# A two-layer ViT tower on one core: a bias load moved, a table load moved, four banks for one turn, and the last two expert tiles summed on TensorE

## The chip, the cores and the metric

The kernel runs on one core of a Trainium2 chip. The metric is the device time of one execution in microseconds (us), the median of several runs. The profile is one execution of the same program, recorded by the hardware profiler.

## What is computed

The input is two images of 5 x 128 x 128; in all there are 512 tokens of width 256, in float32. The reference runs five steps:

```python
h = patch_embed(x)                 # 8x8 patches @ W, then layernorm with gamma
h += attention_16_heads(norm(h))   # key and query projections, softmax, projection out
h += moe_64(norm(h))               # 64 experts, top 8, width 192, and one shared expert
h += gated_attention(norm(h))      # silu(x@Wqk), silu(x@Wv), four chunks of 128, causal, relative bias
# last FFN: 8 experts, top 2, width 1024
topk_values, topk_indices = top_k(x @ router_w.T, 2);  w = softmax(topk_values)
h1 = gelu(x @ w1[e].T + b1[e]);  y = h1 @ w2[e].T + b2[e]
h += sum over the two experts e of w[e] * y[e]
```

Here x is the normalised h. The change touches the fourth and the fifth step, and the place where the fourth begins.

## The kernel before

Tokens lie in NT = 4 tiles of 128 (a token on each partition). Five engines each run a list of their own; semaphores join them. Every list is written by hand, in the order in which its engine runs it: SyncE (SP) issues most loads and stores, GpSimd (POOL) issues the gathers, scatters and expert weight loads, ScalarE (ACT) does activations and issues some loads, TensorE (PE) multiplies and turns (transposes), VectorE (DVE) does the rest.

**The start.** SP loads inputs and weights, fills y0 (the 4 MB array in DRAM that receives the rows of the 64 experts) with zeros (L400), and then loads 18 experts' weights ahead (`load_expert`, L390); the others come as slots of the ring fall free. During the first attention ACT sends a bias table to DRAM and back (L572 to L574), and waits between the two, ahead of its third square root (`roots(3)`, L575).

**The end of the 64 experts.** SP takes the scattered rows of y0 back, 8 loads of 0.5 MB (L412). PE adds four of a token's eight rows by products with diagonal matrices (`combine`, L894); DVE adds the other four (`half_weighted`, L1264) and the product (`combined`, L1269), two rows to a half. ACT builds the 16 diagonals (L619), waits for `s_res`, issues the 1 MB load of the last FFN's output bias `b2_bc` (L621), and waits for the variances with the square root (`roots(4)`, L533). `keep_clock` (L668) is two products of 128 x 512 that nobody reads.

**The second attention.** Each normalised tile (DVE, `normed`, L1031) is turned by PE (`turn`, L665, through `turn1`) into bank `i % 2`, and copied out by ACT (`rows_turned`, L540). PE makes z (L916) and v (L922) of it. ACT runs silu on z (L626); DVE makes q and k of z (L1302) and adds v's bias (L1305); ACT runs silu on v (L628), then on the next tile's z. Square root, silu, exp and gelu each sit in a table of ACT that must be loaded when the function changes (ACT_TABLE_LOAD). Before the last FFN the rows are turned once more into banks 4 and 5, with the router's products (L942) between the turns.

**The last FFN.** The 1024 (token, expert) pairs are sorted by expert into TILES1 = 15 tiles of 128 rows, each expert's rows padded to whole tiles. `row1` holds for each place of a tile its row of y1, twice the token plus which of its two experts (8192 for an empty place), and `tok1` the token. For each tile j POOL gathers the rows (L477), loads w1 and w2 of its expert (L483, L489, rings of 3), and scatters the result to y1 in DRAM (`scatter1`, L494). PE turns the rows (L964), multiplies by w1 (`first_mm`, L976) and w2 (`second_mm`, L986); ACT runs gelu (L652); DVE copies the turned rows (L1397) and adds the bias of the output (`copy_y1`, L1410). After all 15 scatters have landed (L416) SP loads y1 back into `acc_in1` (L418), DVE adds each token's two rows by their gates `ww` (L1427, in the order `finals`), and SP stores the four tiles of h (L421). L127 is what ends each engine's list.

Of the kernel before, what the change touches and what calls it, by code (L numbers as in the profile page):

```python
# [15 lines left out]
P = 128  # L16
# [32 lines left out]
E1, K1, F1 = 8, 2, 1024  # L49
KF = F1 // P  # L50
TILES1 = (K1 * T + E1 * (P - 1)) // P
CB = 16
# [63 lines left out]
def vit_tower(nc, x_in, tok_w, gamma, consts, counters, buckets, w_in, bq_in, bk_in, bv_in, w_out, b_out,  # L116
# [6 lines left out]
    y1 = nc.dram_tensor("y1", (T * K1, D), F32).ap()  # L123
    listed = nc.dram_tensor("listed", (WIDE,), F32).ap()
    bias_rows = nc.dram_tensor("bias_rows", (P, 2 * P), F32).ap()

    with ExitStack() as ctx:  # L127
        def sb(name, shape, dt=F32):
            return ctx.enter_context(nc.sbuf_tensor(name, shape, dt))
# [27 lines left out]
        r1_sb = sb("r1_sb", [P, KD * E1])  # L157
        z_cols = sb("z_cols", [P, 5])
        b1_sb = sb("b1_sb", [P, E1 * KF])
        bias1 = sb("bias1", [P, P])  # L160
# [122 lines left out]
        yb1 = at(3328, 2, D)  # L283
        acc_in1 = at(0, NT, K1, D)

# [13 lines left out]
            log1_mm nm1_ready ex1_done mask1_ready pos1_mm hot1_ready disp1_mm  # L299
            w_rows_ready slots1_ready rows1_to_ready g_xT g_xTs g_h1 g_gelu g_y g_ysb g_b1 final_ready  # L300
            dve_chain""".split()
# [10 lines left out]
         log1_mm, nm1_ready, ex1_done, mask1_ready, pos1_mm, hot1_ready, disp1_mm,  # L312
         w_rows_ready, slots1_ready, rows1_to_ready, g_xT, g_xTs, g_h1, g_gelu, g_y, g_ysb, g_b1, final_ready,
         dve_chain) = s.values()
# [35 lines left out]

        finals = [(i + m, k) for i in range(0, NT, 2) for k in range(K1) for m in range(2)]

# [20 lines left out]
        def _(sp):  # L373
# [25 lines left out]
            sp.wait_ge(zero_set, 1)  # L399
            sp.dma_start(y0.rearrange("(c p) d -> p c d", p=P), spread(zeros, 1, T * K0 // P)).then_inc(zero_out, 16)  # L400
            sp.dma_start(listed[T * K0:WIDE].rearrange("(p c) -> p c", p=1), zeros[0:1, 0:P]).then_inc(zero_out, 16)
            for e in range(E0):
# [12 lines left out]
            for u in range(2):  # L415
                sp.wait_ge(g_out[u], 16 * ((TILES1 + 1 - u) // 2))  # L416
            for i in range(NT):
                sp.dma_start(acc_in1[:, i, :, :], y1[i * P * K1:(i + 1) * P * K1, :].rearrange("(p k) d -> p k d", k=K1)).then_inc(take_in[i], 16)  # L418
            for i in range(NT):
                sp.wait_ge(final_ready, finals.index((i, K1 - 1)) + 1)  # L420
                sp.dma_start(out[tile(i), :], h[:, i, :]).then_inc(fin_out, 16)  # L421
# [4 lines left out]
        def _(pool_e):  # L426
# [30 lines left out]
            pool_e.wait_ge(listed_out, 16)  # L457
            pool_e.wait_ge(zero_out, 16 * 2)
            pool_e.wait_ge(first_ready, 1)
# [9 lines left out]
            for e in range(CHUNKS - XG, E0):  # L469
                scatter(e)  # L470

            w1_rows, w2_rows = (w.rearrange("e p f -> (e p) f") for w in (w1, w2))
# [35 lines left out]
            gather1(4)  # L508
            pool_e.wait_ge(rows1_to_ready, 1)
            for j in range(TILES1):  # L510
                if j + 5 < TILES1:
                    gather1(j + 5)
                if j + 3 < TILES1:
                    load_w1(j + 3)
                if j + 2 < TILES1:
                    load_w2(j + 2)
                if j:
                    scatter1(j - 1)
            scatter1(TILES1 - 1)

        @block.scalar
        def _(act):
# [94 lines left out]
            for i in range(NT):  # L617
                for n, k in enumerate(BY_TENSOR):
                    nc.scalar.activation(diag(i, n), ident, ACT.Copy, scale=wt8[:, i, k:k + 1]).then_inc(diag_ready, 1)  # L619
            act.wait_ge(s_res, NT)  # L620
            act.dma_start(b2_bc, b2.partition_broadcast(P)).then_inc(b2_in, 16)  # L621
            roots(4, all_tiles)
            rows_turned(3, lambda i: i % 2)
# [10 lines left out]
            roots(5, all_tiles)  # L634
            rows_turned(4, lambda i: 4 + i % 2)
            act.wait_ge(nm1_ready, 1)
# [4 lines left out]
            act.dma_start(rows1.rearrange("(i p) d -> p i d", p=P), a[:, :, :]).then_inc(rows1_out, 16)  # L641


            def gelu(j, par):
# [15 lines left out]
        def _(pe):  # L660
# [274 lines left out]
            attend(NT - 1)  # L935
            turn1(4, 0, 4)
            for i in range(NT):
                if i + 1 < NT:
                    turn1(4, i + 1, 5 - i % 2)
                pe.wait_ge(T_sb, 4 * NT + i + 1)  # L940
                for k in range(KD):
                    ins = nc.tensor.matmul(ps[7][:, i * E1:(i + 1) * E1], aT[:, k, tile(i)],  # L942
                                           r1_sb[:, k * E1:(k + 1) * E1], start=(k == 0), stop=(k == KD - 1))
# [45 lines left out]

            keep_clock(6)  # L990
            turn_x1(0, 0)
            first_mm(0, 0)
            turn_x1(1, 1)
            for j in range(1, TILES1):
# [3 lines left out]
                second_mm(j - 1, (j - 1) % 2)  # L998
            second_mm(TILES1 - 1, (TILES1 - 1) % 2)

        @block.vector
        def _(dve):
# [8 lines left out]
            V = nc.vector  # L1011
            V.memset(zeros, 0.0).then_inc(zero_set, 1)
            V.memset(rel_sb[BUCKETS:BUCKETS + 1, :], 1.0).then_inc(zero_set, 1)

# [136 lines left out]
            link(V.tensor_scalar(place_row[:, :], place[:, :], P - 1, None, ALU.bitwise_and))  # L1151
            dve.wait_ge(zero_out, 16 * 2)
            V.tensor_tensor(one_chunk.rearrange("p i k c -> p (i k) c"), spread(con[:, C_ROW128:C_ROW128 + CHUNKS], 1, NT * K0),
# [223 lines left out]

            dve.wait_ge(ex1_done, NT)
            link(V.reciprocal(ww[:, :, 3:4], ww[:, :, K1:K1 + 1]))
            link(V.tensor_tensor(ww[:, :, 0:K1], ww[:, :, 0:K1], ww[:, :, 3:4].broadcast_to([P, NT, K1]), ALU.mult))  # L1380
# [3 lines left out]
            dve.wait_ge(slots1_ready, 1)  # L1384
            empty_nowhere(row1[:, :], row1_f, row1_g).then_inc(rows1_to_ready, 1)


            dve.wait_ge(slots1_ready, 1)
            dve.wait_ge(b2_in, 16)
            def expert_of(j):  # L1390
                return dve.value_load(tile_e[0:1, j:j + 1], min_val=0, max_val=E1 - 1)
# [13 lines left out]
            def copy_y1(j, par):  # L1405
                e = expert_of(j)
                dve.wait_ge(g_y, j + 1)
                if j >= 2:
                    dve.wait_ge(g_out[par], 16 * (j // 2))
                V.scalar_tensor_tensor(yb1[:, par, :], ps[4 + par][:, 0:D], 1.0, ptr(b2_bc, e * D, D),  # L1410
                                       ALU.mult, ALU.add).then_inc(g_ysb, 1)
# [5 lines left out]
            for j in range(1, TILES1):  # L1417
# [55 lines left out]
```

## Time and profile before

| | us |
|---|---|
| median of 3 runs | 440.18 (438.96 to 440.19) |
| the profiled execution | 438.42 |
| its span | 436.6 |
| PE busy | 381.9 (87%) |
| DVE busy | 209.2 (48%) |
| ACT busy | 163.1 (37%) |
| POOL busy | 170.2 (39%) |
| mean granted clock of TensorE | 0.917 |

The span runs from the first instruction to the last; the execution's own time is 1.82 us longer. Starts in all views are counted from the span's start. A float32 product leaves two records of PE in the trace, so that x32 are 16 products. A bracket behind a row is the time in which the engine stood idle before it, and what ended that. PEclk is the clock that the throttle granted, as a share of 2.4 GHz; it takes two values, 1.00 and 0.50 (2.4 and 1.2 GHz). Four stretches matter here: the end of the 64 experts (252 to 270 us), the second attention (270 to 291), the router of the last FFN (291 to 312), and the last FFN with its tail (312 to 436.6).

### The profile page before, as it was taken

The numbers are of one execution on the slowest core, as the hardware profiler recorded it, in microseconds if no ns is written. First come the engines' busy times: TensorE is split into PE (matmuls) and PEld (weight loads), VectorE is DVE, ScalarE is ACT, GpSimd is POOL, SyncE is SP. The second block draws the span as 40 slices with busy tenths as digits, with TensorE's granted clock in tenths as the row PEclk, the third lists the DMA queues.
The fourth block names the chain that finished last, engine by engine and source line by source line (L and its number), as shares of the span: only waits on it lengthen the run. The fifth ranks groups of instructions, "written<-read, shape, count | busy, mean of one in ns | idle before, by whom it ended". The sixth has DMA issues, their size and how long they took to land.

```text
span 436.6 us, 7606 instructions
## 1 busy us (share of the span) xinstructions
PE 381.9 (87%) x2372; PEld 332.0 (76%) x2372; DVE 209.2 (48%) x621; ACT 163.1 (37%) x555; POOL 170.2 (39%) x173
## 2 busy tenths in 40 slices
PE   8399988589999999999999967774699999999980
PEld 7258875469989889999999835643499999999970
DVE  1976985945677885444444438566011111010103
ACT  1159993533232233333333341622053232324220
POOL 4230000067777775444444400000766464644110
PEclk9599998869999999999999998855599999999996
DMA  7999992027999999999701184001799999998404
GB/s 239 372 326 271 266 264 79 1 59 223 306 299 292 289 307 304 294 295 307 210 30 34 36 317 163 2 1 48 245 359 420 392 342 295 338 324 297 158 0 145
DMA packets 45924, 97.69 MB, mean 224 GB/s; under 512 B 8980, under 2 KB 28403, under 8 KB 41918
## 3 DMA queue, kind: packets, MB, share of 16 engines
q1 hardware_dynamic: 32802, 50.68, 39.4%
q0 software_dynamic: 10736, 43.49, 28.9%
q10 hardware_dynamic: 2348, 3.05, 2.0%
q8 instruction: 20, 0.33, 0.3%
q14 instruction: 18, 0.15, 0.1%
HBM read 86.01 MB, written 16.27 MB: 234 GB/s over the span
## 4 chain that ended last, share of the span: by engine, by line
PE 76%; DVE 10%; DMA 6%; issue 3%; ACT 3%; POOL 1%; SPq 0%; DVEq 0%; POOLq 0%
PE bank L759 20%; PE bank L976 13%; PE bank L765 12%; PE bank L986 12%; PE bank L730 6%; DMA wall<-y 2%; PE bank L694 2%; PE bank L665 2%; PE bank L828 2%; PE bank L899 1%; PE bank L676 1%; DVE pool L1156 1%; DMA wall<-rows,tok 1%; PE bank L713 1%; ACT bank L568 1%
## 5 line engine op out<-in xcount | busy, mean ns | idle before, releaser
L759 PE MATMUL bank<-xTs_all,wall 128*128 (+1 forms) x768 | 97.1, 276 | 0.8 <-issue 0.7
L759 PEld LDWEIGHTS bank<-xTs_all,wall 128*128 128x128 f32 x768 | 93.6, 192 | 4.4 <-issue 2.7
L450 POOL DMA_INDIRECT y<-yb,row x64 | 64.5, 1007 | 52.1 <-DVE yb L1211 44.4
L765 PE MATMUL bank<-wall,hid 128*128 128x256 f32 x256 | 65.7, 380 | 0.4 <-DVE yb L1211 0.4
L445 POOL DMA_INDIRECT pool<-rows,tok x32 | 32.7, 1022 | 73.4 <-DVE tok L1180 63.9
L652 ACT ACTIVATE pool<-bank,b1j 128x128 f32<-128x128 f32 x120 | 34.2, 369 | 66.1 <-PE bank L976 66.1
L976 PE MATMUL bank<-pool,wall 128*128 128x128 f32 x480 | 58.0, 281 | 1.0 <-DVE pool L1397 1.0
L976 PEld LDWEIGHTS bank<-pool,wall 128*128 128x128 f32 x480 | 56.6, 197 | 1.6 <-issue 1.6
L590 ACT ACTIVATE pool<-bank 64x128 f32<-64x128 f32 x68 | 18.3, 269 | 105.1 <-PE bank L759 105.1
L986 PE MATMUL bank<-wall,pool 128*128 128x256 f32 x240 | 54.1, 379 | 0.0
L1410 DVE SCALAR_TENSOR_TENSOR pool<-bank,pool 128x256 f32<-128x256 f32 x15 | 6.4, 424 | 90.3 <-PE bank L986 90.3
L986 PEld LDWEIGHTS bank<-wall,pool 128*128 128x128 f32 x240 | 44.5, 190 | 5.5
L1163 DVE TENSOR_TENSOR hid<-bank,pool 128x128 f32<-128x128 f32 x68 | 19.8, 291 | 59.4 <-ACT pool L592 57.6
L765 PEld LDWEIGHTS bank<-wall,hid 128*128 128x128 f32 x256 | 43.8, 191 | 4.1 <-DVE hid L1164 0.8
L483 POOL DMA_INDIRECT wall<-w,w_row x15 | 15.0, 1003 | 62.6 <-DVE tok L1180 56.0
L730 PE MATMUL bank<-pool,xTs_all 128*128 128x256 f32 x128 | 29.4, 380 | 0.0
L568 ACT ACTIVATE bank<-bank,pool 128x256 f32<-128x256 f32 x64 | 29.0, 497 | 1.0 <-DVE pool L1105 0.9
L1211 DVE COPY yb<-bank 128x256 f32<-128x256 f32 x64 | 27.1, 424 | 2.9 <-PE bank L765 1.0
L489 POOL DMA_INDIRECT wall<-w,w_row x15 | 14.9, 995 | 31.4 <-DVE pool L1410 30.5
L730 PEld LDWEIGHTS bank<-pool,xTs_all 128*128 128x128 f32 x128 | 24.0, 190 | 3.4 <-issue 0.3
L1105 DVE TENSOR_REDUCE pool<-bank 128x2 f32<-128x512 f32 x32 | 21.8, 688 | 4.9 <-PE bank L730 4.1
L494 POOL DMA_INDIRECT y<-pool,row x15 | 15.3, 1020 | 17.7 <-DVE pool L1410 14.0
(217 smaller groups left out, 466.2 us busy)
## 6 DMA issues: line engine op xcount, KB each, us to landing
wall<-gate_up SPq DMA_DIRECT2D x64, 384.0 KB
wall<-down SPq DMA_DIRECT2D x64, 96.0 KB
y<-pool SPq DMA_DIRECT2D x1, 4096.0 KB
wall<-down SPq DMA_DIRECT2D x64, 64.0 KB
pool<-y SPq DMA_DIRECT2D x6, 512.0 KB, 10.7
wall<-down SPq DMA_DIRECT2D x64, 32.0 KB
rows<-a ACTq DMA_DIRECT2D x2, 512.0 KB, 2.9
y<-yb,row POOLq DMA_INDIRECT x64, 6.4
```

The lines of the kernel that those rows point to most:

```text
L445: pool_e.indirect_dma_start(xg[:, c % XG, :], None, rows0, bass.IndirectOffsetOnAxis(tok0[:, c:c + 1], 0), bounds_check=T - 1, oob_is_err= ...
L450: pool_e.indirect_dma_start(y0, bass.IndirectOffsetOnAxis(row0[:, e:e + 1], 0), yb[:, e % YB, :], None, bounds_check=T * K0 - 1, oob_is_er ...
L568: nc.scalar.activation(scores, scores, ACT.Exp, bias=nmx[:, n:n + 1], accum_out=esum[:, n:n + 1]).then_inc(exp_done, 1)
L652: ins = nc.scalar.activation(hT1[:, par, f, :], ps[2 * par + n][:, tile(q)], ACT.Gelu, bias=b1j[:, par, f:f + 1])
L730: ins = nc.tensor.matmul(ps[bank][:, par * SEQ:(par + 1) * SEQ], q_one[:, 8 * c + hd + par, tile(i)], kT[:, c, keys], start=True, stop=True)
L759: ins = nc.tensor.matmul(ps[bank][:, tile(m)], gu[:, lo:lo + P], xT[k], start=(k == 0), stop=(k == KD - 1))
L765: ins = nc.tensor.matmul(ps[bank][:, 0:D], hid[:, u, tile(k)], dn[:, k * D:(k + 1) * D], start=(k == 0), stop=(k == 1))
L976: ins = nc.tensor.matmul(ps[2 * par + n][:, tile(q)], w1_ring[j % 3][:, lo:lo + P], xT1[:, par, k, :], start=(k == 0), stop=(k == KD - 1))
L986: ins = nc.tensor.matmul(ps[4 + par][:, 0:D], hT1[:, par, f, :], w2_ring[j % 3][:, f * D:(f + 1) * D], start=(f == 0), stop=(f == KF - 1))
L1105: V.tensor_reduce(nmx[:, n:n + 2], ps[bank][:, :].rearrange("p (a b) -> p a b", a=2), AX_X, ALU.max, negate=True).then_inc(max_done, 1)
L1163: V.tensor_tensor(hid[:, u, 0:P], ps[bank][:, 2 * P:3 * P], sil[:, u, 0:P], ALU.mult)
L1211: V.tensor_copy(yb[:, e % YB, :], ps[4 + n % 2][:, 0:D]).then_inc(y_sb, 1)
```

## The change

Six edits:

- The load of `b2_bc` is issued by ACT behind `roots(4)`. Behind that square root, ahead of the load, ACT runs silu on a column of zeros (`table_sb`), which takes silu's table with it.
- The rows ahead of the last FFN are turned into banks 0, 1, 4, 5, all four before the router's products.
- `keep_clock(6)` ahead of the last FFN is called twice.
- The last LATE1 = 2 of the 15 tiles are not scattered. SP loads y1 back after 13 scatters (SENT1 = 13), into a part of `wall` that the FFN does not use. Since rows of the last two tiles would be missing in y1, SP fills y1 (1 MB) with zeros at the start, between y0 and `listed`.
- For the two tiles PE multiplies their rows by a one-hot matrix with the gate as its value (`place1`, made by DVE from `late_tok1_f` and `late_gate1`), into banks 0, 1, 6, 7, and DVE adds these to h behind the other sums. The gates go through DRAM: ACT stores them (`gates1`), and POOL gathers a column of them for each of the two tiles, in turns 3 and 4 of its loop.
- DVE's order: `tok1` ahead of the gates' division; four additions that make `iota512`; half of the final sums ahead of `copy_y1` of tile 14.

```diff
@@ the start, SP @@
             sp.dma_start(y0.rearrange("(c p) d -> p c d", p=P), spread(zeros, 1, T * K0 // P)).then_inc(zero_out, 16)
+            sp.dma_start(y1.rearrange("(c p) d -> p c d", p=P), spread(zeros, 1, T * K1 // P)).then_inc(zero_out, 16)
...
@@ the end, SP @@
-                sp.wait_ge(g_out[u], 16 * ((TILES1 + 1 - u) // 2))
+                sp.wait_ge(g_out[u], 16 * ((SENT1 + 1 - u) // 2))
...
-                sp.wait_ge(final_ready, finals.index((i, K1 - 1)) + 1)
+                sp.wait_ge(final_ready, finals.index((i, K1)) + 1)
...
@@ POOL @@
+            def gate1_of(n):
+                pool_e.indirect_dma_start(late_gate1[:, n:n + 1], None, gates1.unsqueeze(1),
+                                          bass.IndirectOffsetOnAxis(row1[:, SENT1 + n:SENT1 + n + 1], 0),
+                                          bounds_check=T * K1 - 1, oob_is_err=False).then_inc(late_in, 16)
...
             pool_e.wait_ge(rows1_to_ready, 1)
+            pool_e.wait_ge(rows1_out, 16 * 2)
             for j in range(TILES1):
...
-                if j:
+                if 1 <= j <= SENT1:
                     scatter1(j - 1)
-            scatter1(TILES1 - 1)
+                if 3 <= j < 3 + LATE1:
+                    gate1_of(j - 3)
@@ ACT @@
+            roots(4, all_tiles)
+            nc.scalar.activation(table_sb[:, 0:1], table_sb[:, 1:2], ACT.Silu)
             act.wait_ge(s_res, NT)
             act.dma_start(b2_bc, b2.partition_broadcast(P)).then_inc(b2_in, 16)
-            roots(4, all_tiles)
             rows_turned(3, lambda i: i % 2)
...
-            rows_turned(4, lambda i: 4 + i % 2)
+            rows_turned(4, lambda i: (0, 1, 4, 5)[i])
...
             act.dma_start(rows1.rearrange("(i p) d -> p i d", p=P), a[:, :, :]).then_inc(rows1_out, 16)
+            act.wait_ge(rows1_to_ready, 1)
+            act.wait_ge(rows1_out, 16)
+            act.dma_start(gates1.rearrange("(i p k) -> p i k", p=P, k=K1), ww[:, :, 0:K1]).then_inc(rows1_out, 16)
@@ PE @@
-            turn1(4, 0, 4)
-            for i in range(NT):
-                if i + 1 < NT:
-                    turn1(4, i + 1, 5 - i % 2)
+            for i in range(NT):
+                turn(4 * NT + i + 1, i, (0, 1, 4, 5)[i], a)
+            for i in range(NT):
                 pe.wait_ge(T_sb, 4 * NT + i + 1)
...
             keep_clock(6)
+            keep_clock(6)
...
+            def late_sum1(n):
+                j = SENT1 + n
+                pe.wait_ge(hot1_ready, n + 2)
+                pe.wait_ge(g_ysb, j + 1)
+                for i in range(NT):
+                    nc.tensor.matmul(ps[(0, 1, 6, 7)[i]][:, 0:D], place1[n][:, tile(i)], yb1[:, j % 2, :],
+                                     start=(n == 0), stop=(n == LATE1 - 1)).then_inc(late1_mm, 1)
+
+            for n in range(LATE1):
+                late_sum1(n)
@@ DVE @@
+            for i in range(NT):
+                ins = V.tensor_scalar(iota512[:, tile(i)], con[:, C_ROW128:C_ROW128 + P], float(i * P), None, ALU.add)
+            link(ins)
+            dve.wait_ge(rows1_to_ready, 1)
+            link(V.tensor_scalar(late_tok1[:, :], row1[:, SENT1:TILES1], 1, None, ALU.logical_shift_right))
+            link(V.tensor_copy(late_tok1_f[:, :], late_tok1[:, :]))
...
+            def place_of(n):
+                if n == 0:
+                    dve.wait_ge(late_in, 16 * (8 + LATE1))
+                V.tensor_scalar(place1[n], iota512, late_tok1_f[:, n:n + 1], late_gate1[:, n:n + 1],
+                                ALU.is_equal, ALU.mult).then_inc(hot1_ready, 1)
...
-                    dve.wait_ge(g_out[par], 16 * (j // 2))
+                    dve.wait_ge(g_out[par], 16 * min(j // 2, (SENT1 + 1 - par) // 2))
...
                 copy_y1(j - 1, (j - 1) % 2)
-            copy_y1(TILES1 - 1, (TILES1 - 1) % 2)
-            for i, k in finals:
+                if 7 <= j < 7 + LATE1:
+                    place_of(j - 7)
...
+            for i, k in finals[:NT]:
+                final_sum(i, k)
+            copy_y1(TILES1 - 1, (TILES1 - 1) % 2)
+            for i, k in finals[NT:NT * K1]:
+                final_sum(i, k)
+            for i in range(NT):
+                dve.wait_ge(late1_mm, NT * (LATE1 - 1) + i + 1)
+                dve.wait_ge(final_ready, finals.index((i, K1 - 1)) + 1)
+                V.tensor_tensor(h[:, i, :], ps[(0, 1, 6, 7)[i]][:, 0:D], h[:, i, :], ALU.add).then_inc(final_ready, 1)
```

How the rows move, engine by engine. Line numbers of the changed kernel are its own: its L687 is the turn (L665 before), L963 the router's product (L942), L1457 `copy_y1` (L1410), L1475 the final sum (L1427).

PE, from the last product of the second attention to the router, before:

```order
L892 MATMUL bank<-pool 128x256 x2
L665 MATMUL bank<-con,a 128x128 x4
L942 MATMUL bank<-r_sb,aT 128x8 x2
L665 MATMUL bank<-con,a 128x128 x2
L942 MATMUL bank<-r_sb,aT 128x8 x2
L665 MATMUL bank<-con,a 128x128 x2
L942 MATMUL bank<-r_sb,aT 128x8 x4
L948 MATMUL bank<-pool,counts 128x8 x4
```

and PE in the changed kernel:

```order
L914 MATMUL bank<-pool 128x256 x2
L687 MATMUL bank<-con,a 128x128 x8
L963 MATMUL bank<-r_sb,aT 128x8 x8
L969 MATMUL bank<-pool,counts 128x8 x4
L808 MATMUL bank<-pool,counts 128x8 x10
L975 MATMUL bank<-pool 128x16 x16
L694 MATMUL bank<-con 128x512 x4
```

The number of turns and products is the same; the turns stand together, and `keep_clock` (L694, L672 before) is four products where it was two.

ACT, from the diagonals (L619 before, L636 now) to the first silus of the second attention, before:

```order
L619 ACTIVATE xTs_all<-con,wt 128x128 x16
L621 DMA pool<-b 128x2048
L533 ACT_TABLE_LOAD
L533 ACTIVATE std<-mv 128x4
L540 ACTIVATE aT<-bank 128x2x128 x4
L626 ACT_TABLE_LOAD
L626 ACTIVATE pool<-bank,z_cols 128x128
L628 ACTIVATE pool<-pool 128x256
```

and ACT in the changed kernel:

```order
L636 ACTIVATE xTs_all<-con,wt 128x128 x16
L550 ACT_TABLE_LOAD
L550 ACTIVATE std<-mv 128x4
L638 ACT_TABLE_LOAD
L638 ACTIVATE table_sb<-table_sb 128x1
L640 DMA pool<-b 128x2048
L557 ACTIVATE aT<-bank 128x2x128 x4
L644 ACTIVATE pool<-bank,z_cols 128x128
L646 ACTIVATE pool<-pool 128x256
```

The bias load went from ahead of the square root to behind it, and silu's table from behind the four copies to ahead of them.

DVE at the end of the changed kernel, from `copy_y1` of tile 13:

```order
L1457 SCALAR_TENSOR_TENSOR pool<-bank,pool 128x256
L1475 SCALAR_TENSOR_TENSOR h<-wall,pool,h 128x256 x4
L1438 TENSOR_LOAD tile_e
L1438 ISA x2
L1457 ISA
L1457 SCALAR_TENSOR_TENSOR pool<-bank,pool 128x256
L1475 SCALAR_TENSOR_TENSOR h<-wall,pool,h 128x256 x4
L1486 TENSOR_TENSOR h<-bank,h 128x256 x4
```

Before, eight final sums stood behind the copy of tile 14; now four stand ahead of it and four behind, with four additions of PE's sums last.

## Rows read from the trace of the kernel before

**Rows 1.** Page, part 4: the chain that ended last, its shares by engine.

```profile
PE 76%; DVE 10%; DMA 6%; issue 3%; ACT 3%; POOL 1%; SPq 0%; DVEq 0%; POOLq 0%
```

**Rows 2.** The chain in order of time, 417 to 437: start us, us, what.

```profile
417.13 6.92 PE bank L986 x32
...
424.19 0.43 DVE pool L1410
...
425.55 2.10 DMA y<-pool,row
...
428.32 3.11 DMA pool<-y
```

**Rows 3.** The timeline, 405 to 437: start us, us, engine, line, tile, idle before.

```profile
415.11 1.00 POOL L494 DMA_INDIRECT y<-pool,row  x1 [5.51 <-DVE pool L1410]
...
427.66 1.94 SPq L418 DMA_DIRECT2D pool<-y  x4
...
431.45 2.93 DVE L1427 SCALAR_TENSOR_TENSOR h<-pool,h 128x256 f32<-128x256 f32 x7 [0.54 <-DMA pool<-y]
```

**Rows 4.** Windows: length, busy PE, PEld, DVE, ACT, POOL, PEclk, DMA share, GB/s.

```profile
66.00:68.00 2.00, 0.72 (x3) 0.48 (x4) 1.06 (x4) 0.00 (x0) 0.00 (x0) 0.87 0.26 79
...
256.30:260.80 4.50, 1.10 (x4) 0.68 (x4) 1.00 (x3) 0.00 (x0) 0.00 (x0) 1.00 0.97 373
260.80:266.30 5.50, 5.17 (x16) 4.05 (x17) 5.35 (x13) 0.00 (x0) 0.00 (x0) 0.69 1.01 407
...
312.00:316.00 4.00, 3.39 (x16) 3.14 (x15) 0.60 (x2) 0.00 (x0) 2.99 (x3) 0.50 0.81 285
...
319.00:424.00 105.00, 104.68 (x712) 97.61 (x712) 12.63 (x41) 33.20 (x117) 49.27 (x49) 1.00 0.82 296
```

**Rows 5.** The timeline, 236 to 272.

```profile
252.46 0.38 ACTq L621 DMA_DIRECT2D pool<-b  x1
...
256.30 1.01 DVE L1261 SCALAR_TENSOR_TENSOR h<-pool,wt,h 128x256 f32<-128x256 f32 x2 [0.17 <-DMA pool<-y]
...
260.77 1.00 DVE L1261 SCALAR_TENSOR_TENSOR h<-wall,wt,h 128x256 f32<-128x256 f32 x2 [3.46 <-DMA wall<-y]
...
267.26 0.99 DVE L1261 SCALAR_TENSOR_TENSOR h<-pool,wt,h 128x256 f32<-128x256 f32 x2
```

**Rows 6.** The timeline, 270 to 277.

```profile
270.03 0.20 ACT L533 ACTIVATE std<-mv 128x4 f32<-128x4 f32 x1 [13.77 <-DVE mv L1023]
...
273.27 1.28 ACT L626 ACT_TABLE_LOAD   x1
273.48 1.91 PE L922 MATMUL bank<-wv_sb,aT 128*128 128x256 f32 x4
274.57 0.37 ACT L626 ACTIVATE pool<-bank,z_cols 128x128 f32<-128x128 f32 x1
...
275.49 0.42 DVE L1305 TENSOR_TENSOR pool<-bank,bv_bc 128x256 f32<-128x256 f32 x1
```

**Rows 7.** The chain in order of time, 290 to 319, two pieces.

```profile
295.40 1.52 PE bank L942 x8
...
312.89 5.60 PE bank L976 x32
```

**Rows 8.** The timeline, 303 to 312.

```profile
304.37 3.76 PE L672 MATMUL bank<-con 128*128 128x512 f32 x4
...
311.60 0.69 PE L964 MATMUL bank<-con,wall 128*128 128x128 f32 x2 [3.47 <-DMA wall<-rows,tok]
```

**Rows 9.** The timeline, 62 to 72.

```profile
64.29 0.34 ACTq L572 DMA_DIRECT2D bias_rows<-pool  x1
...
68.49 1.28 ACT L533 ACT_TABLE_LOAD   x1 [2.81 <-DMA bias_rows<-pool]
...
71.37 0.21 ACT L533 ACTIVATE std<-mv 128x4 f32<-128x4 f32 x1 [1.59 <-DVE mv L1023]
```

**Rows 10.** DMA issues by line: KB each, median us from issue to landing.

```profile
wall<-w,w_row POOLq DMA_INDIRECT x30, 7.7
```

More of the change, by code:

```diff
@@ L50 @@
 KF = F1 // P
+LATE1 = 2
 TILES1 = (K1 * T + E1 * (P - 1)) // P
@@ L124, in vit_tower @@
     listed = nc.dram_tensor("listed", (WIDE,), F32).ap()
+    gates1 = nc.dram_tensor("gates1", (T * K1,), F32).ap()
     bias_rows = nc.dram_tensor("bias_rows", (P, 2 * P), F32).ap()
@@ L158, in vit_tower @@
         z_cols = sb("z_cols", [P, 5])
+        table_sb = sb("table_sb", [P, 2])
         b1_sb = sb("b1_sb", [P, E1 * KF])
@@ L283, in vit_tower @@
         yb1 = at(3328, 2, D)
-        acc_in1 = at(0, NT, K1, D)
+        acc_in1 = wall[:, 8 * W1:9 * W1].rearrange("p (i k d) -> p i k d", i=NT, k=K1)
+        place1 = [wall[:, 9 * W1 + n * T:9 * W1 + (n + 1) * T] for n in range(LATE1)]
+        iota512 = wall[:, 10 * W1:10 * W1 + T]
+        late_gate1 = sb("late_gate1", [P, LATE1])
+        late_tok1 = sb("late_tok1", [P, LATE1], I32)
+        late_tok1_f = sb("late_tok1_f", [P, LATE1])
         buck_sb = at(3840, 2 * P, parts=BUCKETS + 1)
@@ L299, in vit_tower @@
             log1_mm nm1_ready ex1_done mask1_ready pos1_mm hot1_ready disp1_mm
-            w_rows_ready slots1_ready rows1_to_ready g_xT g_xTs g_h1 g_gelu g_y g_ysb g_b1 final_ready
+            w_rows_ready slots1_ready rows1_to_ready g_xT g_xTs g_h1 g_gelu g_y g_ysb g_b1 late1_mm final_ready
             dve_chain""".split()
@@ L312, in vit_tower @@
          log1_mm, nm1_ready, ex1_done, mask1_ready, pos1_mm, hot1_ready, disp1_mm,
-         w_rows_ready, slots1_ready, rows1_to_ready, g_xT, g_xTs, g_h1, g_gelu, g_y, g_ysb, g_b1, final_ready,
+         w_rows_ready, slots1_ready, rows1_to_ready, g_xT, g_xTs, g_h1, g_gelu, g_y, g_ysb, g_b1, late1_mm, final_ready,
          dve_chain) = s.values()
@@ L349, in vit_tower @@
         adds += [(NT - 1, K0)]
-        finals = [(i + m, k) for i in range(0, NT, 2) for k in range(K1) for m in range(2)]
+        finals = [(i + m, k) for i in range(0, NT, 2) for k in range(K1) for m in range(2)] + [(i, K1) for i in range(NT)]
+        SENT1 = TILES1 - LATE1
         def added(i, k):
@@ L457, in _ @@
             pool_e.wait_ge(listed_out, 16)
-            pool_e.wait_ge(zero_out, 16 * 2)
+            pool_e.wait_ge(zero_out, 16 * 3)
             pool_e.wait_ge(first_ready, 1)
@@ L1012, in _ @@
             V.memset(zeros, 0.0).then_inc(zero_set, 1)
+            V.memset(late_gate1[:, :], 0.0)
+            V.memset(table_sb[:, :], 0.0)
             V.memset(rel_sb[BUCKETS:BUCKETS + 1, :], 1.0).then_inc(zero_set, 1)
@@ L1151, in _ @@
             link(V.tensor_scalar(place_row[:, :], place[:, :], P - 1, None, ALU.bitwise_and))
-            dve.wait_ge(zero_out, 16 * 2)
+            dve.wait_ge(zero_out, 16 * 3)
             V.tensor_tensor(one_chunk.rearrange("p i k c -> p (i k) c"), spread(con[:, C_ROW128:C_ROW128 + CHUNKS], 1, NT * K0),
@@ L1376, in _ @@
             V.tensor_scalar(w_row[:, :], tile_e[:, :], float(P), con[:, C_PART:C_PART + 1], ALU.mult, ALU.add).then_inc(w_rows_ready, 1)
-            dve.wait_ge(ex1_done, NT)
-            link(V.reciprocal(ww[:, :, 3:4], ww[:, :, K1:K1 + 1]))
-            link(V.tensor_tensor(ww[:, :, 0:K1], ww[:, :, 0:K1], ww[:, :, 3:4].broadcast_to([P, NT, K1]), ALU.mult))
             dve.wait_ge(disp1_mm, 1)
@@ L1384, in _ @@
             dve.wait_ge(slots1_ready, 1)
+            dve.wait_ge(ex1_done, NT)
+            link(V.reciprocal(ww[:, :, 3:4], ww[:, :, K1:K1 + 1]))
+            link(V.tensor_tensor(ww[:, :, 0:K1], ww[:, :, 0:K1], ww[:, :, 3:4].broadcast_to([P, NT, K1]), ALU.mult))
             empty_nowhere(row1[:, :], row1_f, row1_g).then_inc(rows1_to_ready, 1)
+            for i in range(NT):
[4 more added lines that the diff above has]
+            link(V.tensor_copy(late_tok1_f[:, :], late_tok1[:, :]))
             dve.wait_ge(slots1_ready, 1)
             dve.wait_ge(b2_in, 16)
+            def place_of(n):
[3 more added lines that the diff above has]
+                                ALU.is_equal, ALU.mult).then_inc(hot1_ready, 1)
             def expert_of(j):
@@ L1421, in _, with final_sum @@
                 copy_y1(j - 1, (j - 1) % 2)
-            copy_y1(TILES1 - 1, (TILES1 - 1) % 2)
-            for i, k in finals:
+                if 7 <= j < 7 + LATE1:
+                    place_of(j - 7)
+            def final_sum(i, k):
                 dve.wait_ge(take_in[i], 32)
```

## The prediction, made before the changed kernel ran

> **What bounds the kernel now.** I read four views in this order. First the shares of the chain that ended last [rows 1]: TensorE holds 76% of it, and the change takes next to nothing from TensorE's work, so what can be won lies in the other 24%. Then the end of that chain in order of time [rows 2]: the last product ends at 424.05 (417.13 + 6.92), and the span at 436.6. Those 12.55 us are a chain of single steps: a copy (to 424.62), 0.93 until POOL starts, 2.10 for the last scatter to land, 3.11 for the load of y1, the sums, the stores. Third the timelines with their idle times, to see what ends each wait [rows 3, 5, 6, 8, 9], and last the windows, for clock and DMA [rows 4]. From 319 to 424 PE is busy 104.68 of 105 us at clock 1.00; nothing in the change alters that stretch.
>
> **The tail.** Scatter, landing and load of y1 now follow tile 12, not tile 14. POOL starts tile 12's scatter at 415.11 [rows 3]. It lands 2.10 later, as tile 14's does, at 417.2; from SP's first issue at 427.66 to the last load landed at 431.43 it was 3.8 [rows 2, 3], so y1 is back at about 421.0. Four of the eight sums cost 2.93 / 7 = 0.42 each, and are done by 422.7. With up to 0.9 for DVE to read the expert's number in between, the copy of tile 14 still starts at 424.19.
>
> Added are 8 float32 products of 128x256: 16 records at 6.92 / 32 = 0.216 [rows 2], 3.46 us. The first four need only tile 13's rows and cover the copy of tile 14; the products end at 424.05 + 3.5 = 427.55. DVE does its other four sums meanwhile (1.7 us, to 426.3) and then adds PE's four tiles as they come; the last ends near 428.0. Before, the last sum ended at 434.38 (431.45 + 2.93) and the span 2.2 later. So the end is at 430.2 instead of 436.6: **-6.3**. Bounds: with the products at clock 0.50 (3.46 more) -2.8; with quicker last stores -7.0. I take -6.3, since clock 1.00 holds right up to 424 [rows 4]. POOL's two gate gathers (about 1.3 us each with the gap) and DVE's two one-hot tiles lie where POOL is busy 49.27 and DVE 12.63 of 105 us [rows 4]: nothing. ACT's store of the gates, DVE's four additions for `iota512` and its reordered division lie in DVE's and ACT's idle time while the first gather is on its way, to 311.6 [rows 8]: nothing; without that cover they would cost some 2 us.
>
> **The bias load.** At 252.46 its 1 MB goes out between the takes of y0 [rows 5]. DVE has used the second half of tile 0 by 257.3 (256.30 + 1.01) and waits 3.46 for tile 1, with the DMA engines full at 373 GB/s [rows 4, 5]. 1.05 MB at 373 to 407 GB/s are 2.6 to 2.8 us. Behind the wait DVE runs nearly without a gap, so an earlier tile 1 moves everything after it. The cap is the wait itself, 3.46. Late next are the other takes: without the bias the DMA engines would be done near 263.6 (266.3 - 2.7), and DVE wants its last half (267.26 before) at 263.8 to 264.6. The two are level. I take **-3.0**, bounds -2.3 and -3.46. Behind the root the load meets idle DMA engines, and its reader is `copy_y1`, 50 us later.
>
> **Silu's table.** The load (1.28) goes from 273.27, in the chain, to behind the root at 270.23; with a silu of some 0.2 ACT is free at 271.75. The first copy started at 271.43, 1.84 ahead of the table load. So the copies and PE's third and fourth turn come 0.32 later, and z's silu starts near 274.0 instead of 274.57 [rows 6]. But the chain then needs v, whose product ends at 275.39 (273.48 + 1.91, at clock 0.50), just before DVE's 275.49; that too comes 0.3 later. At this clock the edit moves the wait to PE and costs 0.2 to 0.3; at clock 1.00 v would be ready a microsecond sooner, and it gives 0.9. Bounds +0.3 and -0.9, the clock being open, and a value nearer the clock that the row has: **0.0**. The row weighed here is the 0.02 us between the load's end (274.55) and the silu behind it [rows 6]. The Trainium skill, ScalarE: Activation LUTs, section "What ACT_TABLE_LOAD costs", adds a drain of about 1380 ns to the load and puts every switch at about 2.66 us; by that the copies would start 1.4 us later than I say. The trace does not agree: it has 0.02 us there, not 1.38.
>
> **Four banks.** PE's turns and router products end at 296.92 [rows 7], having begun at 291.52, all at clock 0.50. The one gap between them, from the end of the first turns to the first copy, is about 0.45; filling it saves at most that, and the rest is PE's own work. **-0.2**, bounds -0.45 and 0.
>
> **keep_clock twice.** Now it is 3.76 us at clock 0.50, PE then waits 3.47 for the gather, and first_mm of tile 0 starts cold; the clock is 0.50 still from 312 to 316 [rows 4, 8]. Twice is 7.5 us at most, to 311.9, which is 0.3 after the gather lands: +0.3. If the clock rises on the way, PE is done near 310, and first_mm may start at 1.00: its 32 records took 5.60 [rows 7]; at 1.00 they would take 3.6 (104.68 us hold 14.5 tiles of 7.24, less 3.46 for the second product and 0.2 for the turn [rows 4]), 2.0 less, and the turn gives 0.2. Whether the clock lasts through the gap left I can't read: it fell after a stretch with 1.10 busy in 4.50 us, to a mean of 0.69 [rows 4]. I take **-1.0**, between bounds of -2.2 and +0.3.
>
> **The zeros for y1.** SP's queue is full of loads; 1 MB more delays the 18 experts' fill by about 2.7 us. DMA is down to a share of 0.26 from 66 on [rows 4] and expert 0 is needed at 94, so the fill itself is covered. One other transfer runs in it: ACT waits for the bias table's store (issued 64.29) and only then loads the root's table, with 1.59 to spare ahead of the root at 71.37 [rows 9]. If it lands 2.7 later, that costs 1.1. **+0.3**, bounds 0 and 1.1.
>
> **Sum.** -6.3 - 3.0 + 0.0 - 0.2 - 1.0 + 0.3 = **-10.2**. Against the profiled execution (438.42) that gives 428.2. That execution was 1.76 quicker than the median of the runs (440.18); against the median it gives 430.0. I take **429.2**, between them.
>
> **Rivals.**
>
> *The tail gives only part.* y1 comes back after 424, and DVE's first four sums hold the copy of tile 14 and so the second four products. For: DVE's order is fixed, and the copy stands behind them. Against: 3 us from 421.0 to 424.05, and those products start only at 425.8. If the loads land 5 us late, 2 are lost: 431.2.
>
> *The clock stays.* The doubled filler raises the clock for itself alone, +0.3 in place of -1.0, and the bias store costs its 1.1: 431.3. For: it has fallen in gaps before. Against: seven busy microseconds.
>
> *The table is in the way.* The copies, the turns, z and v are held by a full table load of 1.28 behind the silu, not by 0.32: 430.5. Against it: the 0.02 [rows 6]. The drain that the Trainium skill (the same page and section) puts behind each load would do it.
>
> *The bias load was not the cause.* Tile 1 arrives no earlier, because its own rows are what takes the time; 3.0 are missing: 432.2. Against: 4.5 us at 373 GB/s carry 1.68 MB [rows 4], where half a tile is 0.5.
>
> *Slower than before.* POOL's gathers of the gates, 128 single numbers each, land late behind the weight loads; DVE waits for them in its turn 7, ahead of every later copy, and PE with it. POOL issues the last of them after the fourth copy, three tiles or 21.7 us earlier (7.24 a tile between 319 and 424). Weight loads land in 7.7 [rows 10]. Past 21.7 it costs 1 us for each us, and it decides from 32 us on; at 34 the time is 441.
>
> **Chances.** My forecast 0.62; part of the tail 0.11; clock and bias store 0.13; table in the way 0.04; bias load not the cause 0.06; slower than before 0.03; 0.01 for a time within 0.3% by several of these together. About 0.3%, 1.3 us, is what a measurement can tell from no change. So faster 0.96, same 0.01, slower 0.03. Range: down to 426.3, where the table gives 0.9 and the clock its 2.2 or so; up to 432.3, which takes in the first four rivals.
>
> **What would show it.** The loads of y1 issued before the last product ends, and the span's end 6 us behind that product. DVE's wait for tile 1 of y0 under 0.9. The first copy of the second attention 0.3 later behind the root, and v's product the last to release DVE. Clock 1.00 in tile 0 of the last FFN. The root at 71 where it was. I am wrong if the tail is over 8 us, if the wait for tile 1 stays above 2, or if the root at 71 moves by over 0.5.

## The result and the profile after

The changed kernel takes 433.85 us (median of 4 runs, 433.53 to 434.73) against 440.19; the ratio is 0.9877 with a 95% interval of 0.9852 to 0.9902. That is 6.3 us faster. I had forecast 429.2 and a range to 432.3, so the direction was right and the size was not: 4.7 us of the gain did not come.

The profiled execution has a span of 431.1 us, 5.5 less than before. (It lasted 434.73, 3.6 more than its span; the three other runs lie 1.8 to 2.2 above theirs. Spans are therefore compared here, and medians for verdicts.) First the pieces of its chain of waits that matter: start us, us, what.

```profile
65.04 6.63 DMA bias_rows<-pool
...
304.53 7.56 DMA wall<-rows,tok
...
313.44 5.83 PE bank L997 x32
...
417.90 6.91 PE bank L1007 x32
424.81 2.17 PE bank L1028 x10
427.00 1.72 DVE h L1486 x4
```

At the end the last product of w2 is followed by the one-hot products (L1028) and four additions (L1486). Scatter and load of y1 [rows 2] are gone from the chain. The timeline shows why:

```profile
415.88 1.01 POOL L509 DMA_INDIRECT y<-pool,row  x1 [5.51 <-DVE pool L1457]
...
418.02 1.74 SPq L428 DMA_DIRECT2D wall<-y  x4
421.52 0.42 DVE L1457 SCALAR_TENSOR_TENSOR pool<-bank,pool 128x256 f32<-128x256 f32 x1 [6.60 <-PE bank L1007]
421.86 1.66 DVE L1475 SCALAR_TENSOR_TENSOR h<-wall,pool,h 128x256 f32<-128x256 f32 x4
424.64 3.62 PE L1028 MATMUL bank<-pool,wall 128*128 128x256 f32 x16
424.97 0.42 DVE L1457 SCALAR_TENSOR_TENSOR pool<-bank,pool 128x256 f32<-128x256 f32 x1 [1.45 <-PE bank L1007]
```

The loads of y1 are issued at 418.02, 6.8 us before the last product of w2 ends (424.81), where they used to come at 427.66 [rows 3]. DVE's first four sums are over by 423.5, and it still stands idle 1.45 ahead of the copy of tile 14.

At the end of the 64 experts the wait for tile 1 of y0 is 0.95, where it was 3.46 [rows 5]; behind the root come the table load and the silu, and the first copies:

```profile
260.13 1.01 DVE L1296 SCALAR_TENSOR_TENSOR h<-wall,wt,h 128x256 f32<-128x256 f32 x2 [0.95 <-DMA wall<-y]
...
269.26 0.20 ACT L550 ACTIVATE std<-mv 128x4 f32<-128x4 f32 x1 [11.16 <-DVE mv L1058]
269.27 0.35 ACTq L640 DMA_DIRECT2D pool<-b  x1
269.48 1.28 ACT L638 ACT_TABLE_LOAD   x1
...
270.78 0.20 ACT L638 ACTIVATE table_sb<-table_sb 128x1 f32<-128x1 f32 x1
270.90 0.81 ACT L557 ACTIVATE aT<-bank 128x256 f32<-128x256 f32 x2
```

Where the gain was lost is seen between the router and the last FFN:

```profile
301.85 6.44 PE L694 MATMUL bank<-con 128*128 128x512 f32 x8
...
303.51 0.38 ACTq L664 DMA_DIRECT2D gates<-pool  x1
...
304.53 1.02 POOL L492 DMA_INDIRECT wall<-rows,tok  x1 [0.31 <-issue]
...
312.14 0.69 PE L985 MATMUL bank<-con,wall 128*128 128x128 f32 x2 [3.84 <-DMA wall<-rows,tok]
```

ACT's store of the gates goes out 1.0 us ahead of the first gather, and the gather, issued at 304.53, lets PE go at 312.14. Before, with PE released at 311.60 [rows 8], the chain has for the same transfer:

```profile
307.04 4.51 DMA wall<-rows,tok
```

The changed kernel by windows (length, busy PE, PEld, DVE, ACT, POOL, PEclk, DMA share, GB/s):

```profile
304.50:305.50 1.00, 1.00 (x3) 0.43 (x2) 0.15 (x1) 0.00 (x0) 0.97 (x1) 0.50 2.48 102
305.50:306.50 1.00, 1.00 (x3) 0.48 (x2) 0.17 (x1) 0.00 (x0) 0.70 (x2) 0.50 0.00 0
306.50:307.50 1.00, 1.00 (x2) 0.44 (x2) 0.00 (x0) 0.00 (x0) 0.69 (x2) 0.53 0.71 74
307.50:308.50 1.00, 0.80 (x2) 0.00 (x0) 0.00 (x0) 0.00 (x0) 0.69 (x2) 1.00 0.36 49
308.50:309.50 1.00, 0.00 (x0) 0.00 (x0) 0.00 (x0) 0.00 (x0) 0.96 (x1) 1.00 0.71 229
...
310.50:311.50 1.00, 0.00 (x0) 0.00 (x0) 0.00 (x0) 0.00 (x0) 0.70 (x2) 0.67 0.94 377
311.50:312.50 1.00, 0.36 (x2) 0.29 (x2) 0.00 (x0) 0.00 (x0) 0.69 (x2) 0.50 1.19 283
```

A weight load of 1 MB and two gathers are waiting, yet for four us at most 102 GB/s move, and in the second of them nothing at all, with a DMA share of 0.00. The clock rises to 1.00 in the filler (`keep_clock`), near 307.5, but the filler ends at 308.3 with the gather 3.8 us away. The clock goes back while PE still waits (0.67, then 0.50 in the last two lines), and tile 0 of the last FFN takes 5.83, no less than the 5.60 before [rows 7].

The two executions, cut at the same points:

| stretch | before | after | difference |
|---|---|---|---|
| start to the root at 71 | 71.37 | 73.35 | +1.98 |
| to the fourth root | 198.66 | 195.91 | -2.75 |
| to the load of exp's table | 11.36 | 10.93 | -0.43 |
| to the fifth root | 9.22 | 8.40 | -0.82 |
| to DVE's copy of the router's product | 6.33 | 5.83 | -0.50 |
| to the first turn of the last FFN | 14.66 | 17.72 | +3.06 |
| to the last product of w2 | 112.45 | 112.67 | +0.22 |
| to the end | 12.55 | 6.29 | -6.26 |

"Root" is ACT's square root ahead of a normalisation. Between the two profiles my sum of -10.2 came out as -5.5, 4.7 short. The wait for the first gather and the last FFN behind it (the rows +3.06 and +0.22, forecast -1.0) account for 4.3 of that, the start (+1.98, forecast +0.3) for 1.7; the rows between, from the root at 71 to the router, came out 1.3 better than forecast.

### The profile page after: what moved, and what is told of

Same layout as the page of the kernel before. It is cut to its first block, busy times and chain, and to the rows that moved or that the text cites. A ratio compares the mean times of both kernels' runs of the same rounds, so it can differ in the third digit from the quotient of the medians.

```text
span 431.1 us, 7670 instructions
## 1 busy us (share of the span) xinstructions
PE 386.1 (90%) x2392; PEld 333.8 (77%) x2392; DVE 212.9 (49%) x635; ACT 163.2 (38%) x556; POOL 170.3 (40%) x173
## 4 chain that ended last, share of the span: by engine, by line
PE 76%; DVE 9%; DMA 7%; issue 3%; ACT 3%; POOL 1%; SPq 1%; ACTq 0%; POOLq 0%; DVEq 0%
PE bank L781 20%; PE bank L997 13%; PE bank L787 12%; PE bank L1007 12%; PE bank L752 6%; DMA pool<-y 2%; PE bank L716 2%; DMA wall<-rows,tok 2%; PE bank L687 2%; PE bank L850 2%; DMA bias_rows<-pool 2%; PE bank L698 1%; DVE pool L1191 1%; PE bank L914 1%; PE bank L985 1%
## 5 line engine op out<-in xcount | busy, mean ns | idle before, releaser
L460 POOL DMA_INDIRECT y<-yb,row x64 | 64.3, 1005 | 52.1 <-DVE yb L1246 44.1
L1457 DVE SCALAR_TENSOR_TENSOR pool<-bank,pool 128x256 f32<-128x256 f32 x15 | 6.4, 425 | 88.0 <-PE bank L1007 88.0
L1199 DVE TENSOR_TENSOR hid<-bank,pool 64x128 f32<-64x128 f32 x68 | 20.0, 294 | 0.9
```

The costliest lines, as they stand in the source:

```text
L1199: return V.tensor_tensor(hid[P - FR:P, u, P:2 * P], ps[bank][P - FR:P, P:2 * P], sil[P - FR:P, u, P:2 * P], ALU.mult)
```

## The experiments

**What makes the first gather late, and whether the start matters.** Theory A was the store of the gates, theory B the additions for `iota512` or the filler. The first kernel has the store behind the gelus of tile 3; the two gathers of the gates, POOL's wait ahead of them and the one-hot tiles come four turns later:

```diff
-            act.wait_ge(rows1_to_ready, 1)
-            act.wait_ge(rows1_out, 16)
-            act.dma_start(gates1.rearrange("(i p k) -> p i k", p=P, k=K1), ww[:, :, 0:K1]).then_inc(rows1_out, 16)
...
                 gelu(j, j % 2)
+                if j == 3:
+                    act.dma_start(gates1.rearrange("(i p k) -> p i k", p=P, k=K1), ww[:, :, 0:K1]).then_inc(rows1_out, 16)
...
-            pool_e.wait_ge(rows1_out, 16 * 2)
...
-                if 3 <= j < 3 + LATE1:
-                    gate1_of(j - 3)
+                if j == 7:
+                    pool_e.wait_ge(rows1_out, 16 * 2)
+                if 7 <= j < 7 + LATE1:
+                    gate1_of(j - 7)
...
-                if 7 <= j < 7 + LATE1:
-                    place_of(j - 7)
+                if 11 <= j < 11 + LATE1:
+                    place_of(j - 11)
```

> The changed kernel, with the store of the gates to DRAM issued behind the gelus of tile 3, and the two gate gathers and one-hot tiles moved four turns later. Theory A (the store's 528 small packets hold the DMA engines for some 3 us, and the first gather of rows lands behind them): the first gather lands in about 4.5 us instead of 7.56, and the last FFN starts 3.0 us sooner, about 430.8 us in all; if the clock, which had risen in the doubled filler, then lasts, up to 5 us sooner, 429. Theory B (DVE's four additions for iota512 or the doubled filler of PE slow the gather): the gather still takes about 7.5 us, 433.9 in all.

427.96 us (427.14 to 429.21), ratio to before 0.9736 (0.9714 to 0.9757). Its chain and its timeline at the same place:

```profile
304.24 4.62 DMA wall<-rows,tok
```

```profile
301.57 5.38 PE L694 MATMUL bank<-con 128*128 128x512 f32 x8
...
308.90 0.44 PE L985 MATMUL bank<-con,wall 128*128 128x128 f32 x2 [1.95 <-DMA wall<-rows,tok]
...
309.96 3.81 PE L997 MATMUL bank<-pool,wall 128*128 128x128 f32 x32 [0.61 <-DVE pool L1444]
```

The additions and the doubled filler are still in this kernel, and the gather takes 4.62: theory B falls. PE waits 1.95 instead of 3.84, the clock is 1.00 from 308.5 to 313.0, and tile 0 takes 3.81 instead of 5.83. In the profiles the gather is 2.9 us shorter, tile 0 and its turn 2.3; the medians differ by 5.9 (the ratios to the kernel before by 0.0141, 6.2 us). The 0.7 between the two is not placed.

The bias table's read back moved behind the store of the first FFN's rows:

```diff
-            act.wait_ge(bias_out, 16)
-            act.dma_start(bias1[:, :], bass.AP(bias_rows.tensor, P - 1, [[2 * P - 1, P], [1, P]])).then_inc(bias_out, 16)
             roots(3, all_tiles)
...
             act.dma_start(rows0.rearrange("(i p) d -> p i d", p=P), a[:, :, :]).then_inc(rows0_out, 16)
+            act.wait_ge(bias_out, 16)
+            act.dma_start(bias1[:, :], bass.AP(bias_rows.tensor, P - 1, [[2 * P - 1, P], [1, P]])).then_inc(bias_out, 16)
```

> The changed kernel, with the wait for the bias table's store and its read back moved behind the store of the rows of the first FFN, so that no root waits for them. Theory: the store lands 6.63 us after its issue because the fill with weights runs 2.7 us longer, and holds the root; without that the root comes 1.25 us sooner, 432.6 us. Rival (the root is late for another reason, the start of the kernel): no difference, 433.9.

432.65 us (431.0 to 435.01), ratio to before 0.9844 (0.9812 to 0.9876). This is 1.2 below the changed kernel's median, as the theory had it, but the runs spread over 4 us and the interval overlaps the changed kernel's, so it alone decides nothing. The store of the gates is still in its old place here, and the first gather takes 7.07.

> Both edits together. If they are independent: 429.6 us, down to 427.6 if the clock lasts into the last FFN. If one only shifts a wait to the next: more than 431.

427.97 us (427.44 to 429.13), ratio 0.9743 (0.972 to 0.9766): the same as with the store of the gates moved alone. The two edits do not add, and here there is no 1.2. In the kernel with the gates moved alone the bias table's store, which still has to land ahead of the root, did so early enough:

```profile
65.47 0.34 ACTq L590 DMA_DIRECT2D bias_rows<-pool  x1
...
69.39 1.28 ACT L551 ACT_TABLE_LOAD   x1 [2.52 <-DMA bias_rows<-pool]
72.00 0.20 ACT L551 ACTIVATE std<-mv 128x4 f32<-128x4 f32 x1 [1.33 <-DVE mv L1058]
```

ACT has 1.33 us in hand ahead of the root, with the zeros for y1 in place. So a landing of 6.63 us, as in the changed kernel's profile, is not what the zeros bring in every execution.

**The filler.** Both edits, and `keep_clock(6)` once:

```diff
             keep_clock(6)
-            keep_clock(6)
```

> Both edits, and the filler ahead of the last FFN once instead of twice. Theory that the doubled filler helps once the gather lands in time: 2 us slower than the run with both edits, first products at clock 0.50. Rival (the clock falls in the gap anyway, or the filler is of no use): the same time within 0.3 us.

430.48 us (429.3 to 431.13), 2.5 slower than with two. Tile 0 of the last FFN then runs at clock 0.50 again:

```profile
301.79 3.60 PE L694 MATMUL bank<-con 128*128 128x512 f32 x4
...
309.20 0.69 PE L985 MATMUL bank<-con,wall 128*128 128x128 f32 x2 [3.81 <-DMA wall<-rows,tok]
...
310.50 6.12 PE L997 MATMUL bank<-pool,wall 128*128 128x128 f32 x32 [0.61 <-DVE pool L1443]
```

**Single edits on the kernel before.** The zeros for y1 alone:

```diff
+            sp.dma_start(y1.rearrange("(c p) d -> p c d", p=P), spread(zeros, 1, T * K1 // P)).then_inc(zero_out, 16)
```

> The kernel before, plus the fill of y1 with zeros and nothing else. Theory: the bias table's store lands about 2.7 us later (6.6 instead of 3.8), and the root at 71.37 moves by 1.2 us: 441.4. Rival (the start of the changed kernel was slow by its clock, not by this): root within 0.3 us of before, 440.2.

439.48 us against 439.06, ratio 1.0002 (0.9982 to 1.0022): no difference can be told, and the interval leaves room for up to 1.0 us. In its profile the root was held again (ACT idle 4.71 for the bias table's store, root at 72.64), but only by 0.4. The expectation of 1.2 us was wrong.

The store of the gates alone, read by nobody. POOL also waits for it to land, but only behind its fifth gather, so not ahead of the first:

```diff
+            pool_e.wait_ge(rows1_out, 16 * 2)
...
+            act.wait_ge(rows1_to_ready, 1)
+            act.wait_ge(rows1_out, 16)
+            act.dma_start(gates1.rearrange("(i p k) -> p i k", p=P, k=K1), ww[:, :, 0:K1]).then_inc(rows1_out, 16)
```

> The kernel before, plus the store of the gates to DRAM at the place where the changed kernel has it (nobody reads it). Theory A (the store's small packets block the gather): first gather 3 us later, 443.2. Theory B (the additions for iota512 or the filler do it): no difference, 440.2.

442.45 us, ratio 1.0067 (1.0048 to 1.0086): 3.4 slower by the medians, 2.9 by the ratio. Theory A once more, now from the other side:

```profile
307.99 7.29 DMA wall<-rows,tok
```

The same store, but as 128 pieces of 64 bytes instead of 512 of 8. Both waits, ACT's ahead of the store and POOL's behind the gathers, stay:

```diff
-            act.dma_start(gates1.rearrange("(i p k) -> p i k", p=P, k=K1), ww[:, :, 0:K1]).then_inc(rows1_out, 16)
+            act.dma_start(gates1.rearrange("(i p k) -> p i k", p=P, k=4), ww).then_inc(rows1_out, 16)
```

> The kernel before, plus a store of the gates to DRAM at the same place as in the changed kernel, but with all four columns of the tile, so that it is 128 pieces of 64 bytes instead of 512 of 8 (nobody reads it). Theory A1 (the number of pieces is what blocks the gather): first gather about 5.3 us instead of 7.3, 439.8. Theory A2 (any store at this place, by its wait or its write, blocks it): 7.3 us, 442.4.

439.19 us against 439.4, ratio 0.9996 (0.9976 to 1.0015). The DMA lists of the two, in the few us around the store (of its queue the packets, MB and share of the 16 engines; of its issue the KB and the us to landing), and the gather of the second:

```profile
q10 hardware_dynamic: 528, 0.00, 7.2%
...
gates<-pool ACTq DMA_DIRECT2D x1, 4.0 KB, 3.9
```

```profile
q10 hardware_dynamic: 144, 0.01, 2.1%
...
gates<-pool ACTq DMA_DIRECT2D x1, 8.0 KB, 1.4
```

```profile
306.27 4.71 DMA wall<-rows,tok
```

Twice the bytes in a quarter of the pieces land in 1.4 us instead of 3.9, and the gather takes 4.71 instead of 7.29. It is the cutting into small pieces that costs, not the store as such, its waits or its bytes. Number and size of the pieces changed together, so which of the two it is stays open. The Trainium skill, DMA: Bandwidth & Descriptors, section "Specifications", has the engines do a read-modify-write for anything below 512 bytes. Pieces of 8 and of 64 bytes both fall under that, so it does not separate the two stores, which took 3.9 and 1.4 us here.

In all four profiles with a store at this place the gather lands 4.3 to 4.7 us after the store does (4.7 in the changed kernel and in the one with the bias read late, 4.4 with the store alone, 4.3 with the wide store). That is about the 4.5 that a gather takes by itself, as if it began only when the store was done.

The bias load behind the root, alone, and then with the silu of zeros:

```diff
-            act.wait_ge(s_res, NT)
-            act.dma_start(b2_bc, b2.partition_broadcast(P)).then_inc(b2_in, 16)
             roots(4, all_tiles)
+            nc.scalar.activation(table_sb[:, 0:1], table_sb[:, 1:2], ACT.Silu)
+            act.wait_ge(s_res, NT)
+            act.dma_start(b2_bc, b2.partition_broadcast(P)).then_inc(b2_in, 16)
```

> The kernel before, with the bias load of the last FFN behind the fourth root and nothing else. Theory: the wait for tile 1 of y0 falls from 3.46 to about 0.95 and the root comes 2.6 us sooner: 437.6. Rival (it only loses what the clock gives back later): 439 to 440.

> As the run with the bias load behind the root, plus the silu of zeros. Theory: from the root to the end of the second attention's silus 0.4 us less than in that run: 437.2. The rival of the prediction (the table stands in the way of the copies): 0.3 to 1.3 us slower than that run.

436.36 us, ratio 0.993 (0.9905 to 0.9954), and 435.05 us, ratio 0.9922 (0.9896 to 0.9949), against 439.06. The bias load is worth 2.7 us by the medians, 3.1 by the ratio. In its own kernel DVE waits 1.01 for tile 1 of y0, where it was 3.46 [rows 5]:

```profile
258.71 1.01 DVE L1261 SCALAR_TENSOR_TENSOR h<-wall,wt,h 128x256 f32<-128x256 f32 x2 [1.01 <-DMA wall<-y]
```

The silu's part is small: the medians differ by 1.3, the ratios by 0.3 us' worth, with intervals of 1 us each. From the root to the load of exp's table it was 12.05 (267.84 to 279.89) in the one and 11.28 (267.08 to 278.36) in the other. No run shows a cost of it.

The doubled filler alone:

> The kernel before, with the filler ahead of the last FFN twice and nothing else. Theory: the gather lands as before (4.5 us), the doubled filler raises the clock and tile 0 of the last FFN runs at 1.00 (3.8 us instead of 5.6): 2.0 to 2.5 us sooner, about 436.8. Rival (the clock rises only for the filler itself, as in the changed kernel): 439 to 439.4.

437.01 us against 439.4, ratio 0.9963 (0.9942 to 0.9984): 1.6 to 2.4 sooner. Its profile, by windows around PE's wait of 2.50 (308.0 to 310.5):

```profile
308.00:310.50 2.50, 0.01 (x1) 0.00 (x0) 0.00 (x0) 0.00 (x0) 1.98 (x2) 1.00 0.83 320
...
311.50:312.50 1.00, 0.95 (x8) 0.98 (x9) 0.17 (x1) 0.00 (x0) 0.69 (x2) 1.00 0.61 221
312.50:313.50 1.00, 1.00 (x7) 1.00 (x6) 0.00 (x0) 0.00 (x0) 0.69 (x2) 0.55 0.93 393
```

The clock outlives the wait and falls a microsecond into tile 0, which took 5.44. So this execution shows next to nothing of the gain; that others keep the clock for tile 0 is likely, but no trace here shows one. In the kernel with the bias read late the clock even stayed at 1.00 through a wait of 4.45 us and fell 0.4 us after PE had started again, and tile 0 took 6.76. In the changed kernel it fell within the wait of 3.84. So the length of the wait alone does not decide it, and what does stays open.

Four banks alone:

> The kernel before, with the rows ahead of the last FFN turned into four banks and nothing else. Theory: only the gap of 0.45 us between turns and first product goes: 0.0 to 0.5 us sooner, not to be told from no change.

439.43 us against 439.4, ratio 1.0002 (0.999 to 1.0015). From the fifth root to DVE's copy it took 6.05 (290.21 to 296.26) instead of 6.33, the 0.3 us that the edit can give; no measurement of the whole shows it.

The last two tiles' part alone (with the zeros for y1, the store of the gates behind tile 3, and the rest as before):

> The changed kernel with only the part that concerns the last two tiles (and the zeros for y1): bias load and root in the old order, no silu of zeros, two turn banks, filler once, and the store of the gates behind the gelus of tile 3. Theory: from the last product of w2 to the end 6.3 us instead of 12.5, nothing else: 432.8. If the zeros for y1 or the moved store cost something: 433.5 or more.

433.12 us against 439.4, ratio 0.9859 (0.9833 to 0.9885): 6.3 sooner. The end of its chain:

```profile
418.12 6.91 PE bank L1007 x32
425.03 2.17 PE bank L1027 x10
...
427.23 1.72 DVE h L1485 x4
```

From 425.03 to the span's end at 431.3 it is 6.3 us.

Single edits measured: tail 6.3, bias load 2.7, filler 1.6 to 2.4, table 0.3 to 1.3, banks and zeros nothing that can be told. They add to 10.9 to 12.7; with the store of the gates out of the way the kernel has 11.8 (439.76 to 427.96). The store takes 5.9 of them, the filler's gain among them.

## Why the prediction was wrong

**The step that failed** is the sentence on the tail in which the store of the gates, the additions for `iota512` and the reordered division lie "in DVE's and ACT's idle time while the first gather is on its way": nothing. For DVE and ACT that held: the gather is issued 10.1 us behind DVE's copy of the router's product in both profiles. But I asked only whether the engines had room, and not whether the transfer that all of them waited for, the gather, could be held up by the 4 KB store. It is. Nor did the store go out while the gather was on its way, but 1.0 us ahead of it. Sized by its bytes the store is nothing; with its 528 packets (16 more than its pieces) it lands in 3.9 us and puts the first gather from 4.5 to 7.6. The term was +3.0, and the kernels with the store alone and with the store moved show it from both sides. Which part of the DMA path is shared is not shown: while the gather waits, the DMA engines stand idle for a whole microsecond.

**The filler's term** (-1.0) was 0 in the changed kernel, as a second effect of the same store. The gap that I gave it was 1.6 us; it became 3.8, and the clock was down again. With the store out of the way the gap is 0.7 to 2.0 and the term is -2.5 (two fillers against one, both edits in), beyond my bound of -2.2, although tile 0 at clock 1.00 takes 3.81 and not the 3.6 that I worked out. The rival "the clock stays" described what the profile showed, but for a reason that it did not have: PE's wait had grown.

**The tail** (-6.3): -6.26 in the profiles, 6.3 in the run that has it alone. Its steps came out one by one: y1's loads issued before the last product, the first one-hot products covering the copy of tile 14, and 2.4 us from the last addition to the end.

**The bias load** (-3.0): the wait went from 3.46 to 0.95, 2.5 less, and the measured term is -2.7. The rival that the bias load was not the cause is refuted by the kernel that moves it alone.

**Silu's table** (0.0): -0.4 between the profiles. The first copy came 1.64 behind the root (270.90 after 269.26) where it was 1.40, the 0.3 that I worked out; v did not come late, because the clock rose within its product, which took 1.12 instead of 1.91 and was ready at 274.23, just before DVE's 274.27. That is the side of my bounds that I did not take. The silu of zeros began 0.02 behind its table load (270.78) and the copy 0.12 behind the silu's start; the drain that the Trainium skill (ScalarE: Activation LUTs, "What ACT_TABLE_LOAD costs") adds to each load does not show here either, and the rival that rested on it is refuted.

**Four banks** (-0.2): 0.3 in its own run's profile. Of the 0.50 between the main profiles a part is clock, which was still 1.00 up to about 290.7, in the first turns, where it was 0.50 before.

**The zeros** (+0.3): the fill was covered, as said. The wait for the bias table's store exists, and in the changed kernel's profile it held the root by 1.3 us (variances at 72.08, root at 73.35). But from issue to landing it was 3.5 to 6.6 us in the four profiles with the zeros and the wait, and 2.5 to 6.2 in the seven without the zeros. Single executions overlap. Over the runs no cost of the zeros could be told, with up to 1.0 us left open. What sets the landing stays open.

Of the 1.98 us that the changed kernel's profile loses up to that root, the other 0.7 come earlier: the variances are ready that much later. That too may belong to the zeros. The bias table's store was issued at 65.0 to 65.5 in six of the seven profiles with them, and at 63.6 to 64.3 in six of the seven without. No run settles it.

Of the signs that I named, one came against me, the root at 71, which moved by more than 0.5; and tile 0 of the last FFN did not run at clock 1.00. None of them looked at the landing of the first gather, where most of the loss was.

**The other stretches.** 0.82 us less from exp's table to the fifth root came with the clock: it was still 1.00 through PE's first products of that stretch (282.03 to about 283.5); before, the same products (from 283.24) ran at 0.50. I had no term for it.

## What to carry to other kernels

A transfer is priced by how it is cut as well as by its bytes. Before a small strided store or load goes where "nobody waits", count its pieces and ask which transfer behind it somebody does wait for; make it contiguous, or issue it where the engines have slack. The filler for the clock paid here where the work came within 2 us of it, so what delayed that work cost twice. And when an edit is called free because an engine is idle, the same question must be asked of the transfers that are waited for just then. The version with the store moved is the best of all: 427.96 us, 11.8 less than before.

## What the runs showed of the hardware

- A store of 4 KB in 512 pieces of 8 bytes landed in 3.4 to 3.9 us, and a gather issued 1.0 us later took 7.1 to 7.6 instead of 4.5 to 4.9. 8 KB in 128 pieces landed in 1.4 us, and the gather behind it took 4.71.
- Behind the filler the granted clock outlived waits of PE of 0.72 and 1.95 us and stayed up for tile 0 (3.81 us). It outlived waits of 2.50 and 4.45 us too, but fell 2.1 and 0.4 us after PE had started again (tile 0: 5.44 and 6.76). It fell within waits of 3.81 and 3.84 us (tile 0: 6.12 and 5.83).
- One store of 128 KB beside a fill with weights landed 2.5 to 6.6 us after its issue in executions of nearly equal kernels.
